# A mixture of experts at the end of a fused kernel: units, activations and sums of a block set two rounds apart

**Trace summary.** How to read it: one execution, slowest core, us unless ns; L and a number is a source line. 1 busy time by engine, 2 the same in 40 slices (tenths; PEclk the granted TensorE clock), 3 DMA queues, 4 the chain that set the end, 5 groups by cost and what they waited for, 6 DMA issues and landing times. The chain is left out here.

```text
span 4527.1 us, 69078 instructions
## 1 busy us (share of the span) xinstructions
PE 3491.1 (77%) x20397; PEld 1759.6 (39%) x20397; DVE 2946.2 (65%) x6287; ACT 2061.1 (46%) x3690; POOL 1742.0 (38%) x2093
## 2 busy tenths in 40 slices
PE   2489999999999999998399916887787826666664
PEld 0212333332333333332288814555555523444443
DVE  7488888788888878885276656777666733333334
ACT  3336666666666666666277701222222213333332
POOL 1111333333223323332455523566666533444441
PEclk9679999999999999999699958999999966666665
DMA  2111111111111111110233200111111012111115
GB/s 95 25 30 28 37 37 37 32 33 27 28 37 37 37 35 37 36 36 13 78 102 104 101 23 22 35 40 37 37 39 39 30 68 65 53 54 53 55 49 235
DMA packets 122761, 226.29 MB, mean 50 GB/s; under 512 B 36448, under 2 KB 41816, under 8 KB 122280
## 3 DMA queue, kind: packets, MB, share of 16 engines
q1 hardware_dynamic: 85832, 143.91, 12.5%
q0 software_dynamic: 33664, 69.27, 4.8%
q10 hardware_dynamic: 2880, 8.41, 0.5%
HBM read 116.99 MB, written 104.50 MB: 49 GB/s over the span
## 5 line engine op out<-in xcount | busy, mean ns | idle before, releaser
L1217 ACT ACTIVATE b_probs<-b_ps_s 128x512 f32<-128x512 f32 x2048 | 1174.1, 596 | 666.7 <-PE b_ps_s L1261 627.5
L1019 DVE TENSOR_REDUCE b_maxes<-b_ps_m 128x1 f32<-128x1024 f32 x1024 | 1217.1, 1216 | 312.1 <-PE b_ps_m L1249 304.4
L1261 PE MATMUL b_ps_s<-b_qs,b_ks 99*128 99x512 bf16 x2048 | 788.1, 388 | 81.1 <-DMA b_qs<-b_m_parts 37.3
L1249 PE MATMUL b_ps_m<-b_ks,b_qs 96*128 96x512 bf16 x2048 | 637.3, 393 | 67.6 <-DVE b_maxes L1019 47.6
L1273 PE MATMUL b_ps_o<-b_probs,b_vs 128*32 128x512 f32 x4096 | 548.0, 607 | 23.6 <-ACT b_probs L1217 22.8
L1261 PEld LDWEIGHTS b_ps_s<-b_qs,b_ks 99*128 99x128 bf16 x2048 | 198.3, 98 | 876.4 <-ACT b_probs L1217 684.3
L1907 POOL DMA_INDIRECT pair_rows<-e_y_out,e_xin x284 | 319.9, 1127 | 420.3 <-DVE e_y_out L1986 347.0
L938 POOL DMA_INDIRECT slots_in<-b_xn,b_slot x256 | 251.5, 982 | 410.4 <-ACT b_probs L1217 363.9
L2537 POOL DMA_INDIRECT cards_in<-d_cards,d_slot x256 | 252.2, 985 | 180.5 <-DVE d_slot L2815 93.8
L2469 POOL DMA_INDIRECT d_y<-slots_out,d_slot_now x256 | 246.8, 964 | 136.6 <-issue 62.7
L1249 PEld LDWEIGHTS b_ps_m<-b_ks,b_qs 96*128 96x128 bf16 x2048 | 191.4, 100 | 241.3 <-DVE b_maxes L1019 113.9
(11 more groups left out here) (493 smaller groups left out, 6769.6 us busy)
## 6 DMA issues: line engine op xcount, KB each, us to landing
b_qs<-b_q_parts SPq DMA_DIRECT2D x96, 256.0 KB, 8.8
e_xin<-cards_in SPq DMA_DIRECT2D x71, 260.0 KB, 2.6
c_xin<-slots_in SPq DMA_DIRECT2D x71, 256.0 KB, 2.5
slots_out<-c_y_out SPq DMA_DIRECT2D x71, 256.0 KB, 2.0
f_pairs<-pair_rows SPq DMA_DIRECT2D x32, 512.0 KB, 8.2
b_q_parts<-b_qparts SPq DMA_DIRECT2D x16, 768.0 KB, 3.4
a_x<-in_x_dram SPq DMA_DIRECT2D x8, 1024.0 KB, 10.0
out_dram<-f_turned ACTq DMA_DIRECT2D x16, 512.0 KB
```

What stands on the lines that cost most here:

```text
L1019: nc.vector.tensor_reduce(maxes[:, kv, u:u + 1], ps_m[:, u % 2], AX.X, ALU.max).then_inc(m_free, 1)
L1217: nc.scalar.activation(probs[:, s % PROBS, j * HALF:(j + 1) * HALF], ps_s[:, j % 2], ACT.Exp).then_inc(exp_done, 1)
L1249: last = nc.tensor.matmul(ps_m[:, u % 2, half * HALF:(half + 1) * HALF], qs[0:STACK, buffer, h * PX + qt * P:h * PX + qt * P + P], ks[0:ST ...
L1261: nc.tensor.matmul(ps_s[:, j % 2], ks[0:rows, parity, kv * PX + tt * P:kv * PX + tt * P + P], qs[0:rows, parity, h * PX + half * HALF:h * ...
```

**Starting point.**

- median of 3 runs: 4528.78 us (4527.01 to 4529.79)
- time of the profiled execution: 4528.9 us
- its span in the trace: 4527.1 us
- granted TensorE clock, mean over the span: 0.875 of 2.4 GHz
- PE, DVE, ACT, POOL busy, share of the span: 77%, 65%, 46%, 38%
- first unit of the closing mixture (PE): 3746.7 us
- first and last scatter of the closing mixture (POOL): 3766.6 and 4450.6 us

**Task.**

```python
# x: 16384 tokens of 128; 8 experts, each token goes to its best two
h = gelu(x @ W1[e] + b1[e])          # 128 -> 192
y = h @ W2[e] + b2[e]                # 192 -> 128
out = sum over the two chosen e of weight[e] * y
```

**Modification.** Four things, all in `cards_stage`.

1. The text of a round is written in another order on PE, ACT and DVE. `turn_x`, `high_x` and `split_x` work two blocks ahead and not one; both units of a block stand together at the head of PE's round; `second(j - 1)` stands at its end, behind `turn_y(j - 2)`; on ACT `add_bias(j - 1)` goes from near the head of the round to its end; on DVE `low` goes to the head, `weigh_y` to the end, and `fetch` between the two `low`s.
2. `ps_h`, `act_buf` and `total` have two buffers, and the waits that guard them look one block further back.
3. The raw weights of all eight experts have room (no ring); six transfers for four experts each, started by ACT, take the place of 24 on SP, and SP's part ahead of `load_x` has no weights in it.
4. The empty cards go to the spare area in one transfer and not in eight, and DVE makes them with nine copies and not sixteen.

`weigh_y` moved behind everything else in the round. The diff, cut to its core:

```diff
@@ -1772,12 +1772,12 @@
-    RING_X, RING_W, RING_B, RING_A, RING_L, RING_Y = 8, 4, 4, 2, 3, 3
-    AHEAD = RING_X - 3
+    RING_X, RING_W, RING_B, RING_A, RING_Y = 8, 4, 4, 2, 3
+    HALVES, PER_HALF = 2, E // 2
...
-        w_raw = sb("e_w_raw", [P, RING_L, n_w1 + n_w2])
+        w_raw = sb("e_w_raw", [P, E, n_w1 + n_w2])
@@ -1803,17 +1803,17 @@
-        act_buf = sb("e_act", [P, 2, SLOTS])
+        act_buf = sb("e_act", [P, 2, 2, SLOTS])
...
-        total = sb("e_total", [P, SLOTS])
+        total = sb("e_total", [P, 2, SLOTS])
...
-        ps_h = ps("e_ps_h", [P, 2, SLOTS])
+        ps_h = ps("e_ps_h", [P, 2, 2, SLOTS])
...
-        w_in = [sem(f"e_w_in{k}") for k in range(RING_L)]
+        w_in = [sem(f"e_w_in{k}") for k in range(HALVES)]
@@ -1849,16 +1849,6 @@
...
         def _(sp):
-            def load_weights(e):
-                k = e % RING_L
-                if e >= RING_L:
...
-                    sp.wait_ge(w_hi_done, e - RING_L + 1)
-                sp.dma_start(w_raw[:, k, 0:n_w1], W1[e]).then_inc(w_in[k], 16)
-                for u, size in enumerate(sizes):
...
-
...
             def load_x(j):
@@ -1866,22 +1856,18 @@
...
-            for e in range(RING_L):
-                load_weights(e)
...
-            for e in range(E):
-                sp.dma_start(slot_rows(E * REGION + e * SLOTS), xin[:, e]).then_inc(spared, 16)
+            sp.dma_start(cards_in[E * REGION:].rearrange("(e p t) c -> p e (t c)", p=P, e=E),
+                         xin[:].rearrange("p e t c -> p e (t c)")).then_inc(spared, 16)
...
-            for e in range(RING_L, E):
-                load_weights(e)
...
             for j in range(MAX_BLOCKS):
@@ -1924,9 +1910,8 @@
...
-                rows = xin[:, e].rearrange("p t c -> p (t c)")
-                nc.vector.tensor_copy(rows[:, 0:SLOTS], nothing[:])
-                nc.vector.tensor_copy(rows[:, SLOTS:], nothing[:, 0:BT * CARD - SLOTS])
+                nc.vector.tensor_copy(xin[:, e, :, 0:C], nothing[:].rearrange("p (t c) -> p t c", c=C))
+            nc.vector.tensor_copy(xin[:, :, :, WEIGHT], nothing[:, 0:E * BT].rearrange("p (e t) -> p e t", t=BT))
...
@@ -1948,11 +1933,11 @@
...
@@ -1976,7 +1961,7 @@
...
             def weigh_y(j):
@@ -1991,24 +1976,31 @@
             fetch(0)
             fetch(1)
             split_x(0)
+            split_x(1)
             for j in range(MAX_BLOCKS):
+                low(j, 0)
                 if j + 2 < MAX_BLOCKS:
                     fetch(j + 2)
+                low(j, 1)
+                if j + 2 < MAX_BLOCKS:
+                    split_x(j + 2)
                 if j >= 2:
                     weigh_y(j - 2)
-                if j + 1 < MAX_BLOCKS:
-                    split_x(j + 1)
-                low(j, 0)
-                low(j, 1)
             weigh_y(MAX_BLOCKS - 2)
             weigh_y(MAX_BLOCKS - 1)
...
         def _(act):
+            for k in range(HALVES):
+                some = slice(k * PER_HALF, (k + 1) * PER_HALF)
+                act.dma_start(w_raw[:, some, 0:n_w1], W1[some].rearrange("e p m -> p e m")).then_inc(w_in[k], 16)
+                for u, size in enumerate(sizes):
+                    act.dma_start(w_raw[0:size, some, n_w1 + u * C:n_w1 + (u + 1) * C],
+                                  W2[some, u * P:u * P + size].rearrange("e p c -> p e c")).then_inc(w_in[k], 16)
...
-                act.wait_ge(w_in[e % RING_L], 48 * (e // RING_L + 1))
...
+                act.wait_ge(w_in[e // PER_HALF], 48)
...
@@ -2025,9 +2017,9 @@
...
-                if j:
-                    act.wait_ge(lo_done[u], j)
-                nc.scalar.activation(act_buf[0:rows, u], ps_h[0:rows, u], ACT.Gelu,
+                if j >= 2:
+                    act.wait_ge(lo_done[u], j - 1)
+                nc.scalar.activation(act_buf[0:rows, j % 2, u], ps_h[0:rows, j % 2, u], ACT.Gelu,
...
             def high(j, u):
@@ -2035,25 +2027,26 @@
                 act.wait_ge(a_ready[u], j + 1)
                 if j >= RING_A:
...
             def add_bias(j):
-                if j:
-                    act.wait_ge(y_turned, j)
-                nc.scalar.activation(total[:], ps_y[:], ACT.Identity, bias=bias[:, j % RING_B, 2:3]
+                if j >= 2:
+                    act.wait_ge(y_turned, j - 1)
+                nc.scalar.activation(total[:, j % 2], ps_y[:], ACT.Identity, bias=bias[:, j % RING_B, 2:3]
...
             high_x(0)
+            high_x(1)
             for j in range(MAX_BLOCKS):
                 first(j, 0)
+                high(j, 0)
+                first(j, 1)
+                high(j, 1)
+                if j + 2 < MAX_BLOCKS:
+                    high_x(j + 2)
                 if j >= 1:
                     add_bias(j - 1)
-                high(j, 0)
-                first(j, 1)
-                if j + 1 < MAX_BLOCKS:
-                    high_x(j + 1)
-                high(j, 1)
             add_bias(MAX_BLOCKS - 1)
...
         @block.tensor
@@ -2073,10 +2066,10 @@
...
-                if j:
-                    pe.wait_ge(a_ready[u], j)
+                if j >= 2:
+                    pe.wait_ge(a_ready[u], j - 1)
...
@@ -2098,23 +2091,24 @@
                 if j:
...
             turn_x(0)
+            turn_x(1)
             for j in range(MAX_BLOCKS):
                 unit(j, 0)
+                unit(j, 1)
+                if j + 2 < MAX_BLOCKS:
+                    turn_x(j + 2)
+                if j >= 2:
+                    turn_y(j - 2)
                 if j >= 1:
                     second(j - 1, 0)
                     second(j - 1, 1)
-                unit(j, 1)
-                if j + 1 < MAX_BLOCKS:
-                    turn_x(j + 1)
-                if j >= 2:
-                    turn_y(j - 2)
             second(MAX_BLOCKS - 1, 0)
             second(MAX_BLOCKS - 1, 1)
             turn_y(MAX_BLOCKS - 2)
```

More of the change, by code:

```diff
@@ L1851, in _ @@
         def _(sp):
-            def load_weights(e):
-                k = e % RING_L
-                if e >= RING_L:
-                    sp.wait_ge(w_lo_done, e - RING_L + 1)
-                    sp.wait_ge(w_hi_done, e - RING_L + 1)
-                sp.dma_start(w_raw[:, k, 0:n_w1], W1[e]).then_inc(w_in[k], 16)
-                for u, size in enumerate(sizes):
-                    sp.dma_start(w_raw[0:size, k, n_w1 + u * C:n_w1 + (u + 1) * C], W2[e, u * P:u * P + size]
-                                 ).then_inc(w_in[k], 16)
             def load_x(j):
@@ L1950, in _ @@
             assert count[0] == PLAN_STEPS, count
-            dve.wait_ge(spared, 16 * E)
+            dve.wait_ge(spared, 16)
             nc.vector.tensor_copy(pair_at[:, :, :, PAIR], pad_i[:]).then_inc(pads_made, 1)
             for e in range(E):
-                raw = w_raw[:, e % RING_L]
+                raw = w_raw[:, e]
                 dve.wait_ge(w_hi_done, e + 1)
@@ L1978, in low @@
                 dve.wait_ge(hi_done[u], j + 1)
-                tt(act_lo[0:rows, j % RING_A, u], act_buf[0:rows, u], act_hi[0:rows, j % RING_A, u], ALU.subtract
+                tt(act_lo[0:rows, j % RING_A, u], act_buf[0:rows, j % 2, u], act_hi[0:rows, j % RING_A, u], ALU.subtract
                    ).then_inc(lo_done[u], 1)
@@ L2037, in high @@
                     act.wait_ge(act_used, 2 * (j - RING_A) + u + 1)
-                nc.scalar.copy(act_hi[0:rows, j % RING_A, u], act_buf[0:rows, u]).then_inc(hi_done[u], 1)
+                nc.scalar.copy(act_hi[0:rows, j % RING_A, u], act_buf[0:rows, j % 2, u]).then_inc(hi_done[u], 1)
             def add_bias(j):
                 act.wait_ge(act_used, 2 * j + 2)
-                if j:
-                    act.wait_ge(y_turned, j)
-                nc.scalar.activation(total[:], ps_y[:], ACT.Identity, bias=bias[:, j % RING_B, 2:3]
+                if j >= 2:
+                    act.wait_ge(y_turned, j - 1)
+                nc.scalar.activation(total[:, j % 2], ps_y[:], ACT.Identity, bias=bias[:, j % RING_B, 2:3]
                                      ).then_inc(total_done, 1)
             high_x(0)
+            high_x(1)
             for j in range(MAX_BLOCKS):
                 first(j, 0)
+                high(j, 0)
[3 more added lines that the diff above has]
+                    high_x(j + 2)
                 if j >= 1:
                     add_bias(j - 1)
-                high(j, 0)
-                first(j, 1)
-                if j + 1 < MAX_BLOCKS:
-                    high_x(j + 1)
-                high(j, 1)
             add_bias(MAX_BLOCKS - 1)
@@ L2075, in unit @@
                     pe.wait_ge(x_lo_done, j + 1)
-                if j:
-                    pe.wait_ge(a_ready[u], j)
+                if j >= 2:
+                    pe.wait_ge(a_ready[u], j - 1)
                 at = u * P
-                h = ps_h[0:rows, u]
+                h = ps_h[0:rows, j % 2, u]
                 w_hi, w_lo = w_now[:, s, hi1 + at:hi1 + at + rows], w_now[:, s, lo1 + at:lo1 + at + rows]
@@ L2100, in turn_y @@
                 for t in range(BT):
```

(2 more changed lines are left out.)

**Forecast.** A loop of waits bound the kernel; POOL would be next, at 6.2 us a round. 13 us to the first scatter plus 440.2 made 453.2 against 704.8; with 6.2 from the opening, -257.8, so 4271 us, range 4228 to 4372.

**Outcome.** Change in run time: -6.9%.

| | before | after |
|---|---|---|
| median, runs taken beside each other | 4529.26 us (4 runs) | 4215.51 us (4 runs, 4211.06 to 4220.6) |
| ratio, 95% interval | | 0.9309 (0.9292 to 0.9325) |
| time of the profiled execution | 4528.9 | 4220.6 |
| closing mixture, its first instruction to the first `f_pairs` load | 748.4 | 425.1 |
| first unit to first scatter | 19.9 | 14.1 |

Faster, by more than forecast: 4271 was said, with a range from 4228, and 4215.5 came. The profiled execution is 308.3 us shorter. The mixture is 323.3 shorter; the stages ahead of it, whose code is the same, took 15.1 more, and the closing stage the same (69.0).

The account below looks back on a forecast made before the run.

Parts of the forecast that it names:

- What bounds it: Closing mixture: a loop of waits sets the pace before; after the change POOL's four scatters do, 5.06 us plus d.
- PE and the clock: Mixture: PE needs 4.3 us a round at full clock, 7.75 at the lower; occasional clock falls count as nothing.
- The first rival: Mixture: PE becomes the bound as its clock stays low or it repeatedly loses its place; 4381, half-way 4326; chance 0.17.
- POOL's lead covers PE's slow rounds: Mixture: up to three blocks in y_out, 8 us or more, cover the 1.5 us PE loses in a slow round.
- d: Mixture: time a block's scatters wait for DVE's SBUF work; 1.14 us taken, ends 0.14 and 2.1, 0.74 before.
- the second rival: Mixture: d falls under 0.7, giving rounds of 5.2 to 5.8 us and 4200 to 4241; chance 0.08.
- rival 3: Mixture: DVE and POOL block each other for whole instructions; d 2.1, 7.16 us a round, 4339; chance 0.04.
- The tie between POOL and the cards: Mixture: block j + 2's cards await block j - 6's landing, so DVE's work follows POOL's scatters; d 0.8 to 1.4.
- First unit to first scatter: Mixture's start: 19.9 us before; 15.5 at the lower clock, 9.3 at the full one, 13 taken.
- Opening: Ahead of the first unit: SP's x loads no longer wait behind weights, spare transfer landed by 3722.8; 6.2 us gained.
- (4): Mixture: weigh_y waits for y_sent of block j - 5, delaying low; 14.0 us a round, 4824; chance 0.03.
- (5): Mixture: the joints stay because a wait taken for loose isn't; near 4523, the opening's gain alone; chance 0.01.

Follow-up runs that it names:

- pool_plus: Changed kernel plus a memset of an unread tile on POOL ahead of each block's scatters; 4276.5 us, 0.9442 of the kernel before.
- two_scatters: Changed kernel sending two of each block's four scatters, target zeroed in the opening; 4.06 us a round, whole time no measure.
- order_only: Changed kernel with single ps_h, act_buf and total and the earlier, tighter waits; 4209.8 us, 0.9282 of the kernel before.
- loop_only: Changed kernel's new order and buffers with the old opening; 4214.3 us, 0.9300 of the kernel before.
- sp_delay3: Changed kernel with three more register loads on SP ahead of each card load from block 8 on; 4215.5 us, 0.9300 of the kernel before.
- ring12: Changed kernel with twelve card buffers in place of eight; 4210.6 us, 0.9299 of the kernel before.
- low_pair: Changed kernel with both lows in one run after waiting for both highs, fetch behind them; 4247.0 us, 0.9368 of the kernel before.
- buffers_only: Kernel before plus only the double buffers and their looser waits; 4246.2 us, 0.9369 of the kernel before.
- act_fetch_late: Changed kernel with fetch moved from DVE to ACT and raw weights held until the spare transfer lands; 4205.3 us, 0.9271 of the kernel before.

**Why the prediction was wrong.**

**What bounds it.** Right. POOL's scatters follow each other without a break; pool_plus and two_scatters show it from both sides. Starts are 1.27 apart and a scatter takes 0.96, as read.

**PE and the clock.** Right. The first rival (0.17) stood on a clock that would keep falling, and the steady rounds of after stayed at 1.00 with PE idle for about 1 us in each. The falls that I had forecast came in other kernels of the same order: from 3780 to 4100 the mean was 0.95 in order_only, 0.94 in loop_only and 0.91 in pool_plus, and single stretches of 10 us went down to 0.66. POOL's idle time in order_only and loop_only still never passed 0.35 between two scatters. So the argument that POOL's lead covers PE's slow rounds is borne out there, and after did not need it. PE's own round at the full clock is 4.06 us, and 4.3 was said. One reading was loose: rounds of 10.83 and 7.41 us, mixed so that the mean clock is 0.67, give 9.4 and not 9.78; the sum did not use it.

**The step that failed: d.** "The first is hit in 0.68/1.27 of the rounds for 0.34 on average, the second always, for 1.4 less half of 1.27", and, "I take 1.14". It was 0.17: 0.09 from the first `low`, 0.06 from the weights' copy, 0.02 from the second `low`. The 71 rounds were forecast 69.4 us too long, and d is 68.9 of that; the opening and the start, 3.9 too little, bring it to the 65.5 by which the mixture was forecast too long. The range for the round, 5.2 to 7.16, held what came (5.23) at its very edge, and the second rival (d under 0.7, 4200 to 4241), which is what came, was given 0.08. Three assumptions were at fault, and the trace of after gives each a number:

- I added stretches as if hits on them were independent. A scatter released behind the first `low` sets the start of the next, 1.27 after it or later, and this comes as the second `low` ends: 27 of 284 scatters met its last 0.05 us and lost 0.04 each. None lost more in it.
- I took the weights' copy and the second `low` behind it for one hold of 1.4. Of 26 scatters that came to their point in the weights' copy, 13 were held, for 0.33, and all until its end, none through the `low`; 11 that came to it in the small bias copy ahead were not held at all.
- I let a piece hold every scatter whose point lies in it. What decides is which of the two began first, to some 0.04 us. The 13 that were not held had begun before the weights' copy or up to 0.04 after it, the 13 that were held 0.05 to 0.3 after it; at the first `low` none was held that began up to 0.01 after it, and all that began from 0.10 after it. The same line parts them in sp_delay3 (`low`: none up to 0.04, all from 0.05) and ring12 (weights' copy: 8 not held, up to 0.03, 47 held, from 0.05).

Two scatters of after, one that began 0.14 behind the start of the weights' copy and one that began 0.06 ahead of it:

```profile
3810.39 0.63 DVE L1954 CAST e_w_now<-e_w_all 128x896 fp32r x1
3810.53 1.32 POOL L1893 DMA_INDIRECT pair_rows<-e_y_out,e_xin  x1 [0.30 <-issue]
...
3857.87 0.95 POOL L1893 DMA_INDIRECT pair_rows<-e_y_out,e_xin  x1 [0.30 <-issue]
3857.93 0.63 DVE L1954 CAST e_w_now<-e_w_all 128x896 fp32r x1
```

In before, of 65 scatters that came in the second `low`, 60 were held to the end of the weights' copy, for 0.74 in the mean, and low_pair does it again (36 of 43, 0.85). So one unbroken piece does hold a scatter across several instructions, and my d of before was right as it was read (0.74 in a round that has it, 0.67 in the mean of all). The estimate for after used that for pieces which a register load or a late `high` cuts.

The Trainium skill, page "SBUF — State Buffer", section "Who interferes with whom", has it that the instruction that issues first has the shared ports for its whole length, and that the other waits it out and no bandwidth is shared. It says so of DVE's 2-port modes, and of DVE instructions with two SBUF inputs only against a GpSimd instruction that reads SBUF, as the scatter does, which takes its row numbers from `e_xin`. On POOL's side the trace agrees: who began first decides, and the wait ends with a DVE instruction (the weights' copy, 13 of 13; behind the first `low` it ran on through the gap to the start of the bias copy in 15 of 17). That DVE would wait for a whole scatter does not show: the `low` at 4002.93 began inside the scatter of 4002.49 and took 0.69. In the steady rounds DVE's bias copy took 181 ns in place of 154 and the weights' copy 633 in place of 610, and only 3 of the 71 bias copies waited for the end of a scatter, up to 0.22 us (rival 3, 0.04, fell). That holds for the scatter and not for all that POOL does: behind the memset of pool_plus DVE's copies did wait to its end.

**Why the pieces meet POOL so seldom** is only half settled. The tie between POOL and the cards, from which I had d "between 0.8 and 1.4", sets which piece is met but not what it costs: moved (sp_delay3) or cut (ring12), it leaves d at 0.25. With four scatters and the pieces apart d was 0.17 to 0.31 whatever else changed, and 0.54 to 0.70 with one piece (before, buffers_only, low_pair). That POOL sets its own pace belongs to it: in two_scatters, with the same pieces, PE's round brings nearly every block's scatter onto the first `low`, and d is 0.60. Why a held scatter is let in at one border of two DVE instructions and not at another is open, and so is whether d of 0.17 in after and 0.26 in order_only belongs to the kernels or to the two executions.

**First unit to first scatter.** 13 taken between 9.3 and 15.5; 14.1 came, +1.1.

**Opening.** -6.2 said, -3.4 came. The step was "I take 3722.8" for the landing in the spare area. Counted from the stage's start that was 13.1 us and it came at 15.9, just past the late end (15.3) of the bounds given: the transfer shares with the weights. Everything behind it kept its distances. act_fetch_late shows the collision by itself, 7.0 against 11.2 us.

**Sum.** Forecast -257.8. Opening +2.8, start +1.1, 71 rounds 370.8 in place of 440.2, -69.4: -323.3, as measured. The stages ahead gave back 15.1, which I can't explain. They run before anything that was changed; over the twelve changed kernels the mixture began between 3708.1 and 3724.8 with no relation to what was edited, so the whole-program number has some 15 us in it that belong to no step.

**The other rivals.** (4), `weigh_y` held by the landing of three blocks back: five such waits, 2.4 us. (5), the joints stay: order_only and buffers_only each remove them.

**What to carry to other kernels.**

Before you add up how often a scatter on POOL will meet DVE's work, draw the pieces of that work with the gaps between them: one piece of 2 us cost 0.70 us a block, the same work in two or three pieces 0.17 to 0.26, and without the copies 0.03 to 0.04. Then ask of each scatter whether it begins before the piece or behind its start. When a loop's two joints can be opened by order or by buffers, try each alone: either was enough here, and buffers cost memory that the order did not need. Hits that follow from each other's delay are not independent, so lay a whole block out in time and don't multiply shares.
